# Two mixture-of-experts layers: all eight experts on every row, against rows sorted by expert into tiles of 128

### What does this kernel compute?

```python
def ffn(x, Wr, Wg, Wu, Wd):            # 4 x 512 tokens of 256, E = 8 experts, K = 2, F = 256
    probs = softmax(x @ Wr)
    topk_w, topk_idx = top_k(probs, K)
    topk_w = topk_w / sum(topk_w)
    for i in range(E):
        w_i = sum(topk_w * (topk_idx == i), axis=-1)
        h = silu(x @ Wg[i]) * (x @ Wu[i])
        output = output + w_i * (h @ Wd[i])
    return output

x = x + attn_a(layernorm(x))
x = x + ffn(layernorm(x))              # the first of the two layers in question
x = x + attn_b(layernorm(x))
x = x + ffn(layernorm(x))              # the second, with the same weights
x = x + lightning(layernorm(x))        # then four more layers
...
```

### What does the change do?

The expert layer is rewritten. At its start the eight experts' weights come from DRAM in 16 pieces; ScalarE makes the high part of each and GpSimd the low part, and all stay in SBUF. The tokens are handled in two groups of 8 x 128. For each group VectorE picks the two experts of each token and works out a slot for each of the 2048 pairs of a token and an expert, by prefix sums within a partition and a matmul with a triangle of ones across partitions; each expert's slots start at a multiple of 128, so 23 tiles of 128 rows hold any split. GpSimd scatters the rows into a DRAM buffer by indirect DMA (16 of them a group, 128 rows of 1 KB each). Each tile is loaded back, transposed, and multiplied by its own expert's weights, which TensorE finds at an offset that it loads into a register; now the rows are stationary and the weights move. The hidden rows are transposed as well. The results are stored to a second DRAM buffer; GpSimd gathers each token's two rows (16 indirect DMAs a group), and VectorE adds them to `x` by their shares. Tiles are never skipped: all 46 are computed in each layer. The load of `wo` for the layer after the first expert layer moves to that layer's own start, and its matmuls wait for it.

```diff
+GROUPS = 2
+GB = B // GROUPS
+GROUP = GB * NT
+TILES = (GROUP * P * K2 + E2 * (P - 1)) // P
+EXPERT = KD * 2 * F2 + FC * DM
+PIECE = EXPERT // 2
+PIECES = E2 * 2
+PIECES_HELD, ROWS_HELD, OUTS_HELD, PAIRS_HELD = 5, 4, 3, 4
...
+    wgt = c.region(f"moe_weights{c.layer}", WEIGHTS_AT, 2 * E2 * EXPERT, F32R)
+    w_flat = wgt[:, :].rearrange("p (a m) -> p a m", a=2)
+    sb = c.carve(c.region(f"moe_parts{c.layer}", PARTS_AT, PARTS, F32R), 0)
+    xp = sb("xp", [P, 2, 2, KD, P], F32R)
+    hp = sb("hp", [P, 2, 2, FC, P], F32R)
+    work = c.region(f"moe{c.layer}", WORK_AT, WORK)
+    sb = c.carve(work, 0)
+    xn2 = sb("xn2", [P, NT, DM])
+    sb("more_pairs", [P, PAIRS_HELD * 2 * DM - NT * DM])
+    pairs = work[:, 0:PAIRS_HELD * 2 * DM].rearrange("p (n k d) -> p n k d", n=PAIRS_HELD, k=2)
+    raw = work[:, NT * DM:NT * DM + PIECES_HELD * PIECE].rearrange("p (n m) -> p n m", n=PIECES_HELD)
...
+    rows_in = sb("rows_in", [P, ROWS_HELD, DM])
+    gate = sb("gate", [P, 2, F2])
+    hid = sb("hid", [P, 2, F2])
+    outs = sb("outs", [P, OUTS_HELD, DM])
...
+    terms = ((0, 0), (0, 1), (1, 0))
+    COMBINE_AT = TILES + 5
+    STEPS = ALL + 3
...
+            def ranks(g):
+                pe.wait_ge(c.s_order.s, c.s_order.at(0, 16))
+                pe.wait_ge(c.sel_ready.s, c.sel_ready.at(0, g + 1))
+                pe.wait_ge(S.free.s, S.may_fill(0))
+                bank = S.fill("ranks", g)
+                n = E2 * GROUP
+                nc.tensor.matmul(bank[:, 0:n], earlier, flat(sel[:]), start=True, stop=False)
+                nc.tensor.matmul(bank[:, 0:n], ones, flat(before[:]), start=False, stop=True)
+                nc.tensor.matmul(bank[:, n:n + E2], ones, upto[:, :, GROUP - 1], start=True, stop=True)\
+                    .then_inc(S.full.s, 1)
+            beside = {0: (), 6: (lambda: turn(2),), 7: (lambda: router(2),), 8: (lambda: turn(3),),
+                      9: (lambda: router(3),), 13: (lambda: ranks(1),)}
+            def turn_rows(n):
+                pe.wait_ge(*landed(c.s_rows_in, n))
+                pe.wait_ge(A.free.s, A.may_fill(0))
+                bank = A.fill("x", n)
+                for kd in range(KD):
+                    mm = nc.tensor.transpose(bank[:, kd * P:(kd + 1) * P], rows_in[:, n % ROWS_HELD, kd * P:(kd + 1) * P],
+                                             c.ident[:])
+                mm.then_inc(A.full.s, 1)
+            held = {}
+            def up(n):
+                if n % TILES == 0:
+                    pe.wait_ge(c.tiles_ready.s, c.tiles_ready.at(0, n // TILES + 1))
+                at = pe.value_load(offset[0:1, n // TILES, n % TILES:n % TILES + 1], min_val=0, max_val=(E2 - 1) * EXPERT)
+                held[n] = at
+                pe.wait_ge(A.free.s, A.released(0, "x", n))
+                pe.wait_ge(D.free.s, D.may_fill(0))
+                bank = D.fill("up", n)
+                for a, w in terms:
+                    for kd in range(KD):
+                        mm = nc.tensor.matmul(bank[:], xp[:, n % 2, a, kd, :],
+                                              wgt[:, bass.ds(at + (w * E2 * EXPERT + kd * 2 * F2), 2 * F2)],
+                                              start=((a, w, kd) == (0, 0, 0)), stop=((a, w, kd) == (1, 0, KD - 1)))
+                mm.then_inc(D.full.s, 1)
...
+            def down(n):
+                at = held.pop(n)
+                pe.wait_ge(A.free.s, A.released(0, "h", n))
+                pe.wait_ge(O.free.s, O.may_fill(0))
+                bank = O.fill("down", n)
+                for a, w in terms:
                     for f in range(FC):
+                        mm = nc.tensor.matmul(bank[:, 0:DM], hp[:, n % 2, a, f, :],
+                                              wgt[:, bass.ds(at + (w * E2 * EXPERT + KD * 2 * F2 + f * DM), DM)],
+                                              start=((a, w, f) == (0, 0, 0)), stop=((a, w, f) == (1, 0, FC - 1)))
+                mm.then_inc(O.full.s, 1)
+            router(0)
+            turn(1)
+            router(1)
+            ranks(0)
+            pe.wait_ge(c.up_lo.s, c.up_lo.at(0, PIECES))
+            turn_rows(0)
+            turn_rows(1)
+            up(0)
+            for n in range(STEPS):
+                if n + 2 < ALL:
+                    turn_rows(n + 2)
+                if n + 1 < ALL:
+                    up(n + 1)
+                for more in beside.get(n, ()):
+                    more()
+                if n < ALL:
+                    turn_hidden(n)
+                if 0 <= n - 1 < ALL:
+                    down(n - 1)
+            pe.wait_ge(c.xn_ready.s, c.xn_ready.at(0, B))
+            turn_batch(c.xn, "next")
...
+            def exponentials(g):
+                act.wait_ge(c.lg_ready.s, c.lg_ready.at(0, g + 1))
+                nc.scalar.activation(flat(ex), flat(lg), ACT.Exp).then_inc(c.ex_ready.s, 1)
+            def split_hi(n):
+                act.wait_ge(*landed(c.s_raw_piece, n))
+                nc.scalar.activation(wgt[:, n * PIECE:(n + 1) * PIECE], raw[:, n % PIECES_HELD, :], ACT.Identity)\
+                    .then_inc(c.up_hi.s, 1)
...
+            for n in range(PIECES - 4):
+                split_hi(n)
+            exponentials(0)
+            for n in range(PIECES - 4, PIECES):
+                split_hi(n)
...
+            def combine(m):
+                g, i = m // GROUP, m % GROUP
+                b, t = m // NT, m % NT
+                dve.wait_ge(c.s_gathered[m % PAIRS_HELD].s,
+                            c.s_gathered[m % PAIRS_HELD].at(0, 16 * K2 * (m // PAIRS_HELD + 1)))
+                for k in range(K2):
+                    ins = nc.vector.scalar_tensor_tensor(out=c.x[:, b, t, :], in0=pairs[:, m % PAIRS_HELD, k, :],
+                                                         scalar=share[:, g, k, i:i + 1], in1=c.x[:, b, t, :],
+                                                         op0=ALU.mult, op1=ALU.add)
+                    if k + 1 < K2:
+                        link(ins)
+                ins.then_inc(c.combined.s, 1)
+            def rows_lo(n):
+                dve.wait_ge(A.full.s, A.may_read(0))
+                bank = A.read("x", n)
+                dve.wait_ge(c.x_hi.s, c.x_hi.at(0, n + 1))
+                nc.vector.tensor_tensor(xp[:, n % 2, 1].rearrange("p k t -> p (k t)"), bank[:, 0:KD * P],
+                                        xp[:, n % 2, 0].rearrange("p k t -> p (k t)").bitcast(F32), ALU.subtract)\
+                    .then_inc(A.free.s, 1)
...
+            keep_logits(0)
+            for step in norm(1):
+                step()
+            keep_turned("xt", 1)
+            keep_logits(1)
+            for step in choose(0) + place(0):
+                step()
+            n2, n3, pick, put = norm(2), norm(3), choose(1), place(1)
+            last = COMBINE_AT + GROUP
+            beside = {0: n2[:1], 1: n2[1:2], 2: n2[2:3], 3: n2[3:], 4: n3[:1], 5: n3[1:2],
+                      6: [lambda: keep_turned("xt", 2), n3[2]], 7: [lambda: keep_logits(2), n3[3]],
+                      8: [lambda: keep_turned("xt", 3)], 9: [lambda: keep_logits(3), pick[0]], 10: pick[1:2],
+                      11: pick[2:3], 12: pick[3:], 13: put[:2], 14: put[2:]}
+            for m in range(GROUP):
+                beside[COMBINE_AT + m] = [lambda m=m: combine(m)]
+            after = norm(B)
+            for m, step in enumerate(after):
+                beside[last + m] = [step]
+            rows_lo(0)
+            rows_lo(1)
+            hidden(0)
+            for n in range(STEPS):
+                if n + 2 < ALL:
+                    rows_lo(n + 2)
+                if n + 1 < ALL:
+                    hidden(n + 1)
+                if n < ALL:
+                    hidden_lo(n)
+                for more in beside.get(n, ()):
+                    more()
+            for m in range(GROUP, B * NT):
+                combine(m)
...
+        @block.gpsimd
+        def _(pool):
+            def split_lo(n):
+                pool.wait_ge(c.up_hi.s, c.up_hi.at(0, n + 1))
+                nc.gpsimd.tensor_tensor(w_flat[:, 1, n * PIECE:(n + 1) * PIECE], raw[:, n % PIECES_HELD, :],
+                                        w_flat[:, 0, n * PIECE:(n + 1) * PIECE].bitcast(F32), ALU.subtract)\
+                    .then_inc(c.up_lo.s, 1)
+            def scatter(g):
+                pool.wait_ge(c.slots_ready.s, c.slots_ready.at(0, g + 1))
+                pool.wait_ge(c.xn_ready.s, c.xn_ready.at(0, g * GB + GB - 1))
+                for i in range(GROUP):
+                    for k in range(K2):
+                        nc.gpsimd.indirect_dma_start(
+                            c.xg[g][:, :], bass.IndirectOffsetOnAxis(ap=slots[:, g, k, i:i + 1], axis=0),
+                            xn_of[i // NT][:, i % NT, :], None).then_inc(c.s_scattered[g].s, 16)
+            def gather(m):
+                g, i = m // GROUP, m % GROUP
+                if i == 0:
+                    for n in range((g + 1) * TILES - OUTS_HELD, (g + 1) * TILES):
```

(197 more changed lines are left out.)

414 lines of the change are left out of this document (177 added, 237 removed).

### What did one profiled run look like?

The page is one execution under the profiler, slowest core; times in us unless marked ns, Lnnn a source line. Parts: engine busy times, 40 slices in busy tenths (PEclk is TensorE's granted clock), DMA queues, the critical chain, the costliest instruction groups (busy, mean ns, idle before and its releaser), DMA issues. The chain is left out here.

```text
span 3013.1 us, 45808 instructions
## 1 busy us (share of the span) xinstructions
PE 2751.8 (91%) x15624; PEld 1915.8 (64%) x15624; DVE 1571.1 (52%) x4445; ACT 875.0 (29%) x1436; POOL 979.5 (33%) x1093
## 2 busy tenths in 40 slices
PE   7999999999999999999978999999999857888885
PEld 3434448887556565688866888888888643434444
DVE  4565545555646557455544333333333574555556
ACT  2344434443101111244432222222222112233321
POOL 0000017777545445477770122222221101122210
PEclk8999999999999999999989999999999776889887
DMA  3000010000000000200000000000000000000000
GB/s 145 1 0 0 0 65 40 0 0 0 1 1 0 0 0 0 84 1 0 0 14 1 15 15 15 1 15 15 15 1 1 11 15 1 1 0 0 0 0 28
DMA packets 6332, 37.93 MB, mean 13 GB/s; under 512 B 320, under 2 KB 4416, under 8 KB 4544
## 3 DMA queue, kind: packets, MB, share of 16 engines
q1 hardware_dynamic: 6208, 36.34, 3.1%
HBM read 34.24 MB, written 2.10 MB: 12 GB/s over the span
## 5 line engine op out<-in xcount | busy, mean ns | idle before, releaser
L603 PE MATMUL banks<-back 32*128 32x512 f32 (+3 forms) x1088 | 357.1, 586 | 30.5 <-DVE back L613 21.2
L365 PE MATMUL banks<-moe_parts 128*128 128x512 f32 x1536 | 366.9, 394 | 16.8 <-POOL moe_parts L471 10.4
L365 PEld LDWEIGHTS banks<-moe_parts 128*128 128x128 f32 x1536 | 286.2, 190 | 79.7 <-issue 22.5
L1447 PE MATMUL banks<-lin_parts 128*128 128x512 f32 x1152 | 307.5, 412 | 19.3 <-DVE lin_parts L1703 15.5
L840 ACT ACTIVATE back<-banks 128x1024 f32<-128x1024 f32 (+3 forms) x256 | 216.4, 863 | 293.4 <-PE banks L724 293.4
L1638 DVE TENSOR_TENSOR ffn_pack<-banks,back 128x512 f32<-128x512 f32 x128 | 88.5, 691 | 391.1 <-PE banks L1460 391.0
L1447 PEld LDWEIGHTS banks<-lin_parts 128*128 128x128 f32 x1152 | 212.0, 193 | 77.7 <-issue 31.2
L603 PEld LDWEIGHTS banks<-back 32*128 32x128 f32 x1088 | 131.6, 193 | 184.5 <-DVE back L617 78.0
L724 PE MATMUL banks<-back 32*128 32x512 f32 (+3 forms) x1024 | 233.6, 565 | 7.5 <-DVE back L635 2.8
L617 DVE TENSOR_REDUCE back<-banks 128x1 f32<-128x512 f32 x272 | 176.2, 686 | 107.5 <-PE banks L603 102.5
L1768 POOL TENSOR_TENSOR ffn_pack<-ffn_pack 128x256 f32<-128x256 f32 x112 | 82.6, 737 | 456.7 <-ACT ffn_pack L1601 455.3
(11 more groups left out here) (235 smaller groups left out, 5043.6 us busy)
## 6 DMA issues: line engine op xcount, KB each, us to landing
back<-p_raw SPq DMA_DIRECT2D x8, 1024.0 KB, 4.8
back<-p SPq DMA_DIRECT2D x1, 7696.0 KB, 21.5
ffn_pack<-ffn SPq DMA_DIRECT2D x1, 6144.0 KB, 26.8
back<-p SPq DMA_DIRECT2D x1, 5152.0 KB, 14.9
back<-p SPq DMA_DIRECT2D x2, 1792.0 KB, 8.1
out<-x SPq DMA_DIRECT2D x4, 512.0 KB, 3.0
x<-x_in SPq DMA_DIRECT2D x1, 1536.0 KB, 12.8
small_pack<-small SPq DMA_DIRECT2D x1, 619.0 KB, 5.0
```

Source lines behind the costliest of these rows:

```text
L365: mm = nc.tensor.matmul(bank[:], up[:, n % 2, a, which, kd, :], xp[:, b, kd, :], start=((a, b, kd) == (0, 0, 0)), stop=((a, b, kd) == (1, ...
L603: nc.tensor.matmul(bank[:, 0:n], qs[head_rows[j], hg, qi * P:(qi + 1) * P], ks[head_rows[j], hg, 0:n], start=True, stop=True).then_inc(D.f ...
L1447: mm = nc.tensor.matmul(bank[:], wp[:, a, m, kd, r * P:(r + 1) * P], xp[:, b, x, kd, :], start=((a, x, kd) == (0, 0, 0)), stop=((a, x, kd) ...
```

### How fast was the old version?

| | |
|---|---|
| time, median of 3 | 3010.43 us (3008.34 to 3013.32) |
| span of the profiled execution | 3013.1 us |
| TensorE busy | 2751.8 us (91%) |
| VectorE busy | 1571.1 us (52%) |
| ScalarE busy | 875.0 us (29%) |
| GpSimd busy | 979.5 us (33%) |
| mean granted TensorE clock | 0.946 of full |

### What was expected?

TensorE was taken to bound the expert layer at 303.8 us; replacing it with 64 + 166 + 4 + 28 = 262 us saves 84 over both layers, and the moved load adds 8: 2934, predicted as 2935 us, between 2850 and 3050.

### Did it help?

New time over old: 0.9646, so faster.

The kernel after takes 2902.9 us (median of 4, 2898.7 to 2913.3) against 3010.2 for the kernel before on the same chip: a ratio of 0.9646, with a 95% interval of 0.9625 to 0.9666, or 107 us faster. The forecast was 2935 us, in a range of 2850 to 3050, with 0.78 for faster. The profiled executions differ by 3013.1 - 2897.0 = 116 us.

What follows compares the result with a forecast made beforehand.

Steps and rivals of the forecast that it cites:

- What bounded the layer before: Expert layer of the kernel before: TensorE sets the pace, 280.3 of 303.8 us being its two matmul groups.
- The head: Start of the new expert layer: weight splits, slot choice, 16 scatters and landing, 64 us with TensorE nearly idle.
- What releases the scatters: Start of the new layer: GpSimd splits take some 31 us, small VectorE steps beside them 0.514 us each, slots ending shortly after.
- The loop: Matmuls and transposes over 46 tiles in the new expert layer: 3.6 us a tile, 166 us a layer.
- The stall: Between the two groups' tiles: few us lost where the second group's rows come late, 4 us in the total.
- The tail and the moved load: Layer's end: last stores, 16 gathers and additions, 28 us; the 2 MB load moved to the next layer adds about 8.
- The sum: Whole expert layer: 64 + 166 + 4 + 28 = 262 us, 42 less than before, 84 for both layers.
- The way to a slower kernel: TensorE's queue drains at register loads and hand-overs, tiles 5 us, indirect DMAs 2: layer 355 us, kernel 3120; slower 0.19.

### Why was the forecast right, and where its terms were off?

The change replaces all eight experts on every row by tiles of 128 rows that are sorted by expert through DRAM. The main cause of the measured 107 us: TensorE has about half the work in an expert layer, 142 us busy in place of 289, and the layer gives back more than half of that gain in stretches where TensorE has next to nothing to do: with 147 us less to do, the first layer is 55 us shorter. Before, an expert layer took 303.8 us, 284 of them its two groups of matmuls. Now 46 tiles take 145 us (135 without one stall), and a head of 68 us and a tail of 27 stand around them (65 and 26 in the second layer).

- **What bounded the layer before.** The forecast read TensorE as the pace-setter there. Right, with a remainder: with the repeated splits of the weights nearly removed from the kernel before and its matmuls left alone, it took 0.9934 of its time, 20 us less (12 to 28). The rest of the 107 us is put down to the matmuls that are no longer made: at the 0.239 and 0.130 us that one costs, 46 tiles need 101 us of them, where the kernel before had 284 (the forecast's 280 leaves out the last 26 matmuls of a layer).
- **The head.** Forecast at 64 us: 31 of splitting on GpSimd, a slot calculation ending a few us later, 16 scatters at a guessed 1.4 us, 8 of landing and filling. Measured 68.3 and 65.1. The sum is close, in part by luck, for two errors offset each other. GpSimd was done only at 39 us into the head: its 16 subtractions took 28.5 us, but it stood for 4.8 ahead of the last four, since ScalarE's last four pieces come behind the exponentials, for which ScalarE waited 7.9 us on VectorE. The scatters began 6 us later. Against that, a scatter took 1.26 us, 20 for the 16, and the first transpose came 3.7 us behind the last one. That all scatters lie on the path is shown: with every scatter issued twice the kernel took 0.9916 of the time before in place of 0.9646, 81 us more, and both waits for scattered rows in the first layer grew by 20.1 us, the full 16 x 1.26.
- **What releases the scatters.** One link was seen too faintly. The forecast noted that small VectorE steps are slow beside GpSimd, yet took the splits as what the head is made of; with GpSimd's subtractions cut to a sliver, the kernel took 0.9505 of the time of the one before in place of 0.9646, and the first head 54.5 us. So of a head of 68 us some 20 are VectorE waiting for GpSimd; 14 came back there, and 6 went to a new wait for ScalarE, which had twice the copying. The same link makes the head vary between executions in which its program is the same: 65.2, 68.3 and 71.4 us with four, six and eight small steps slowed.
- **The loop.** Forecast at 3.6 us a tile: 2.2 of matmuls, 0.6 of transposes and 0.8 for the register load, the hand-overs and a low clock. This is the term that was mis-sized. An undisturbed tile takes 2.53 us, at full clock: 2.2 of matmuls, 0.3 of transposes, and nothing for the rest. The average without the stall is 2.9, since some steps also carry the second group's routers and slots, and the first tiles are slow; 46 tiles took 135 us and not 166. The register load that finds a tile's expert, and the offsets worked out for its matmuls, cost nothing that can be seen: TensorE was 95 to 97% busy in the loop apart from the stall, and none of its waits in a steady stretch was for its own sequencer. With 54 tiles in place of 46 the loop took 155 us, 2.86 each, and an added tile cost 2.53.
- **The stall.** Forecast at 4 us, where the second group's first tile waits for its rows. It was about 10: 7.3 us of wait, and slower matmuls behind it. With four more tiles ahead of it the wait was gone, and the loop took 10 us less than its tiles would have added otherwise.
- **The tail and the moved load.** Forecast at 28 and 8 us; measured 27 and 26 for the tail, and 9 from its end to the next layer's first matmul, 7.5 of them from the issue of the load. With the wait moved to the first reader, 7.1 us went from that place.
- **The sum.** 262 us a layer were forecast, and head, loop and tail took 240 and 236: 48 us less than forecast in the two layers, which is the loops (with the stall 170 forecast, 145 measured, so 2 x 25 = 50), and the heads and tails, which make up for each other but for 2 us. Some of the 48 went elsewhere: the moved load took 9 and not 8 us, the start of the layer behind the second expert layer about 3 more than before, the other layers 3.5 together, and the profiled execution of the kernel before was 3 us longer than the 3010 that the sum starts from. So the profiled execution of the kernel after, at 2897.0 us, is 37 below the sum of 2934, and the median 31.
- **The way to a slower kernel** had tiles of 5 us and indirect DMAs of 2 us. Both prices were wrong by far, 2.9 and 1.26. The danger was real in kind, though: with twice the scatters the kernel ran at 0.9916 of the time before, and three quarters of the gain were gone.

### What carries over to other kernels?

Halving TensorE's work is worth only what the new serial stretches leave of it: count the idle head and tail of a layer as carefully as its matmuls, since here they took 95 us of 240. Where a chain of small VectorE steps releases the rest, keep large GpSimd operations on SBUF away from it in time, or move them to another engine. And in a loop over tiles whose data pass through several engines, one tile of slack between an operation and its reader went with a TensorE that was busy for 95% and more; more or less slack was not tried.

### What did the runs show of the hardware?

- **Small VectorE steps lasted as long as a GpSimd operation.** 128x4 steps on VectorE, 0.16 us alone, took 1.72 to 1.77 us each while GpSimd made subtractions of 768 columns one after the other (19.6 us for 11, 1.78 each). VectorE's operations that read PSUM beside one SBUF operand kept their 0.42 us beside GpSimd's scatters (562 to 582 us). The Trainium skill, in "SBUF — State Buffer", section "Who interferes with whom", says that the two engines share one pair of ports under an exclusive lock, and that a VectorE instruction with two SBUF inputs contends for it with a GpSimd instruction that reads SBUF. The trace agrees: of the steps that multiply two SBUF operands, one ends at 450.93 us, and the subtraction beside it at 450.9.
- **An indirect DMA of 128 rows of 1 KB** costs GpSimd 0.96 us and 0.30 us to the next one, for scatters as for gathers, and the scattered rows land 2.4 us after the issue.
- **After an idle stretch TensorE starts slowly.** At the start of the loop, with a mean granted clock of 0.52 over the head, six matmuls of 512 columns took 2.92 us, and 1.63 some us later. The loop's steady stretch ran at the 2.4 GHz level (1.00).
- **Matmuls with addresses from a register kept the pace of others.** In the steady stretch from 522 to 553 us the six matmuls of 512 columns took 1.63 us together, no more than in a dense stretch of the kernel before (6 x 0.239 = 1.43, and the last one's fill). How late a register load would have to come to be seen was not tried.
